# Two of the four low-half pieces of the second weights: from VectorE in front of the expert tiles to GpSimd in attention turns 5 and 7

## The chip, the cores and the metric

The kernel runs on one core of a Trainium2 chip. The time is that of one execution on the device in microseconds (us); of several runs the median is given. The engines are TensorE (PE in the rows, with its weight loads as PEld), VectorE (DVE), ScalarE (ACT), GpSimd (POOL) and SyncE (SP, which issues transfers). Each engine works through its own list of instructions in order and waits for others by semaphores.

## The reference

The input `x` has 32 batches of 256 rows of 128 values. Six vectors for each batch come from a small product, `mod = silu(c) @ wmod`. Then

```python
h = layernorm(x) * (1 + ca) + sa
g, a = sigmoid(h @ Wg.T + bg), sigmoid(h @ Wd.T + bd)
v = h @ Wv.T + bv
x = x + ga * scan(a, (1 - a) * v) * g          # h_t = a_t * h_(t-1) + b_t along a batch
h = layernorm(x) * (1 + cb) + sb
# each row chooses 2 of 8 experts by softmax(h @ gate_w.T + gate_b)
y_e = relu(h @ w1[e] + b1[e]) @ w2[e] + b2[e]   # 128 -> 512 -> 128
x = x + gb * (p1 * y_e1 + p2 * y_e2)
```

The text calls the first half attention and the second half the expert part.

## The kernel before

**Attention** goes in 16 turns over groups of four tiles of 128 rows. In each turn TensorE makes three projections, ScalarE the sigmoids, and VectorE runs `scan(g)`: `u`, two scans `hs`, and `r = tg * hs` (lines 927 to 935). TensorE transposes `r` (line 1332), VectorE adds the residual into `pay` (940) and takes the statistics of the second norm (861) and those of groups six turns ahead (855). At the end of some turns VectorE has the variances of a batch of groups (`variances(n)`, its last result at line 881), and GpSimd makes their scales in `scales(n)` (a power at line 549, then 551 and 553). In between, the rows of a few groups at a time are routed: `choose` and `place_rows` on VectorE end in `idx` (1069), and GpSimd scatters the rows of four tiles per group to DRAM with indirect transfers (`scatter(g)`, line 562), sorted by pair of experts. GpSimd's list is written out by turn: scatters that stand before the scales of the turn, the scales, and scatters behind them. Turn 7 is the first with a scatter, and it stands behind the scales.

**The expert part** reads the sorted rows back in tiles of 256 rows (45 here), each with one pair of experts. To keep precision the products run in fp16 with every operand as a high and a low half: three products for each. The weights come into `w1f` and `w2f` as fp32 during attention. ScalarE makes the high half of the second weights, `w2hi`, in eight copies of 512 columns, one in each of turns 3 to 10 (`w_high`, line 688), and counts them in `w2_hi`. VectorE makes the low half, `w2lo = w2f - w2hi`, in four pieces of 1024 columns (`w_low`, line 1104), after the table of tiles is ready. They stand between the low halves of the first two tiles' inputs, `x_low(0, 0)` and `x_low(0, 1)` (line 1227): the order is the last three pieces of `w1lo`, `x_low(0, 0)`, pieces 0 and 1 of `w2lo`, `x_low(0, 1)`, pieces 2 and 3, `split(0, 0)`.

For each tile TensorE transposes the input (`turn`, line 1439), ScalarE and VectorE make its high and low half, `layer1` multiplies it with both experts' first weights (lines 1453 to 1455), ScalarE applies the relu (`hidden`, 751), VectorE splits the result into halves (`split`, 1234 and 1236; the low halves are written over `w2f`), and `layer2` of the tile before follows (1465 to 1473). SyncE loads the tiles' rows (429, 432), and GpSimd writes the result back with indirect transfers (586). In front of the first `layer2` TensorE waits for `w2_split`, which the last piece of `w2lo` raises, and for `drop_ready`.

Of the kernel before, what the change touches and what calls it, by code (L numbers as in the profile page):

```python
# [18 lines left out]
ALU = mybir.AluOpType  # L19
# [9 lines left out]
H, E = 512, 8  # L29
# [31 lines left out]
NORM2_IN = [()] * 2 + [(g,) for g in range(NG - 5)] + [(NG - 5, NG - 4), (NG - 3,), ()]  # L61
MOD2_IN = [()] * 3 + [(g,) for g in range(NG - 5)] + [(NG - 5, NG - 4), (NG - 3,)]
XN_ACT = 0
WP = 512
PAIRS = E * (E - 1) // 2
TW = 2 * P
# [22 lines left out]
def adaln_moe_kernel(nc, x, Wg, bg, Wv, bv, Wd, bd, gate_w, gate_b, w1, b1, w2, b2, c, wmod, out):  # L89
# [6 lines left out]
    with ExitStack() as ctx:  # L96
        def sb(name, shape, dt=F32):
            return ctx.enter_context(nc.sbuf_tensor(name, shape, dt))

        def sem(name):  # L100
            return ctx.enter_context(nc.semaphore(name))
# [7 lines left out]
        w2hi = sb("w2hi", [P, E * H], F16)  # L109
        w2lo = sb("w2lo", [P, E * H], F16)  # L110
# [18 lines left out]
        w2f = sb("w2f", [P, E * H])  # L129
# [125 lines left out]
        ident_done, iota_done = sem("ident_done"), sem("iota_done")  # L255
        dve_step, act_step, pool_step = sem("dve_step"), sem("act_step"), sem("pool_step")
        setup_pe, setup_dve, setup_act = sem("setup_pe"), sem("setup_dve"), sem("setup_act")
        w1_hi, w2_hi, w1_split, w2_split = sem("w1_hi"), sem("w2_hi"), sem("w1_split"), sem("w2_split")
        gb_ready, gb_copied = sem("gb_ready"), sem("gb_copied")
        var_ready, slow_scales, quick_scales = sem("var_ready"), sem("slow_scales"), sem("quick_scales")  # L260
# [30 lines left out]
        def slot(g):  # L291
            return g % RING
# [31 lines left out]
        def sg_of(g):  # L324
            return [f <= g <= l for f, l in zip(FIRST, LAST)].index(True)
# [28 lines left out]
        def scaled1(eng, g):  # L354
            scaled(eng, [g in first for _, first, _ in BATCHES].index(True))
# [20 lines left out]
        def loop_turns(eng):  # L376
            return eng.value_load(table[3:4, 0:1], min_val=MIN_TURNS, max_val=MAX_TURNS)

        def last_turn(eng):
            return eng.value_load(table[3:4, 1:2], min_val=MIN_TURNS - 1, max_val=MAX_TURNS - 1)  # L380
# [102 lines left out]
        def _(pool):  # L483
# [60 lines left out]
            def scales(n):  # L544

                y, nm = batch_cols(rstd, n), batch_cols(nmr, n)
                var, tot, t, half = (batch_part(x, n) for x in (mhvar, total, newton, root))
                pool.wait_ge(var_ready, sum(k not in QUICK for k in range(n + 1)))
                mark(pool.tensor_tensor(y, var, half, ALU.pow))  # L549
                join()  # L550
                mark(pool.tensor_tensor(t, tot, y, ALU.mult))
                join()
                pool.tensor_scalar(nm, t, -0.5, None, ALU.mult).then_inc(slow_scales, 1)

            def scatter(g):
                sg = sg_of(g)
                pool.wait_ge(idx_ready, sg + 1)
                pool.wait_ge(h2_ready, g + 1)
                pool.wait_ge(gb_copied, g + 1)
                for j in range(GT):  # L560
                    t = g * GT + j
                    pool.indirect_dma_start(sorted_rows, bass.IndirectOffsetOnAxis(idx[:, t:t + 1], 0),  # L562
                                            pay[:, slot(g) * GT + j, :], None).then_inc(
                                                scattered[slot(g)] if sg < NSG - 1 else scattered_late[g - FIRST[sg]], 16)

            for turn in range(NG):
                before, behind = SCATTER_IN.get(turn, ((), ()))
                for g in before:
                    scatter(g)
                for n, (end, _, _) in enumerate(BATCHES):  # L570
                    if end == turn and n not in QUICK:
                        scales(n)
                for g in behind:
                    scatter(g)
# [27 lines left out]
        def _(act):  # L602
# [13 lines left out]
            def normalize(g):  # L616

                after(act, xnT_ready, g - 1)
                scaled1(act, g)
                for j in range(GT - XN_ACT, GT):  # L620
                    t = g * GT + j
                    ins = act.activation(xn[g % 2][:, j * P:(j + 1) * P], xrow(t), ACT.Identity,
                                         bias=nmr[:, t:t + 1], scale=rstd[:, t:t + 1])
                ins.then_inc(xna_ready, 1)

            def modulate(g):
                act.wait_ge(xnT_ready, g + 1)
                after(act, z_ready, 3 * (g - 1))
                for b in range(GB):
                    bb = g * GB + b  # L630
                    ins = act.activation(hT[g % 2][:, b * S:(b + 1) * S], bank[0][:, b * S:(b + 1) * S],  # L631
                                         ACT.Identity, bias=sa[:, bb:bb + 1], scale=ca1[:, bb:bb + 1])
                ins.then_inc(hT_ready, 1)
# [51 lines left out]
            def w_high(n, arrived, f, hi, done):  # L685

                act.wait_ge(arrived[n // 2], 16)
                act.activation(hi[:, n * WP:(n + 1) * WP], f[:, n * WP:(n + 1) * WP], ACT.Copy).then_inc(done, 1)

            NP = E * H // WP  # L690
            if XN_ACT:
                for g in range(2):
                    normalize(g)
            act.wait_ge(setup_dve, DVE_MODA)
            modulate(0)
            if XN_ACT:
                normalize(2)
# [4 lines left out]
            for turn in range(NG):  # L702
                if XN_ACT and turn + 3 < NG:
                    normalize(turn + 3)
# [85 lines left out]
        def _(dve):  # L790
# [118 lines left out]
            def normalize(g):  # L909

                if XN_ACT == GT:
                    return
                after(dve, xnT_ready, g - 1)
                scaled1(dve, g)
                for j in range(GT - XN_ACT):
                    t = g * GT + j
# [184 lines left out]
            def w_low(n, f, hi, lo, done):  # L1101

                piece = slice(n * E * H // 4, (n + 1) * E * H // 4)
                ins = dve.tensor_tensor(lo[:, piece], f[:, piece], hi[:, piece], ALU.subtract)
                if n == 3:
                    ins.then_inc(done, 1)
# [118 lines left out]
            def x_low(it, n):  # L1225
                dve.wait_ge(xh_ready, it * BUFS + (n + 1))
                dve.tensor_tensor(xl[n % 2][:, :], bank[4 + n % 2][:, 0:TW], xh[n % 2][:, :], ALU.subtract
                                  ).then_inc(xl_ready, 1)
# [30 lines left out]
            turns = loop_turns(dve)  # L1259
            dve.wait_ge(w1_hi, E * H // WP)  # L1260
            dve.wait_ge(w2_hi, E * H // WP)
            for n in range(1, 4):
                w_low(n, w1f, w1hi, w1lo, w1_split)
            x_low(0, 0)
            w_low(0, w2f, w2hi, w2lo, w2_split)
            w_low(1, w2f, w2hi, w2lo, w2_split)
            x_low(0, 1)
            w_low(2, w2f, w2hi, w2lo, w2_split)
            w_low(3, w2f, w2hi, w2lo, w2_split)
# [22 lines left out]
        def _(pe):  # L1292
# [142 lines left out]
            def turn(it, n):  # L1435

                pe.wait_ge(x_tile_in[n % BUFS], it * 16 + (n // BUFS * 16 + 16))
                for t in range(HALVES):
                    ins = pe.transpose(bank[4 + n % 2][:, t * P:(t + 1) * P], xin[n % BUFS][:, t, :], ident[:, :])  # L1439
                ins.then_inc(xT_ready, 1)  # L1440

            def experts_of(it, n):
                code = pe.value_load(table[1:2, bass.ds(it * BUFS + n, 1)], min_val=0, max_val=E * E - 1)
                return experts(pe, code)

            def layer1(it, n, ex):
                pe.wait_ge(xl_ready, it * BUFS + (n + 1))
                for e in range(2):
                    after(pe, hf_ready, it * (2 * BUFS) + (2 * n - 1 + e))
                    for cc in range(HC):  # L1450
                        o = bank[2 * e + cc // 2][:, (cc % 2) * TW:(cc % 2 + 1) * TW]
                        whi, wlo = (w[:, bass.ds(ex[e] * H + cc * P, P)] for w in (w1hi, w1lo))
                        pe.matmul(o, whi, xh[n % 2][:, :], start=True, stop=False)  # L1453
                        pe.matmul(o, whi, xl[n % 2][:, :], start=False, stop=False)  # L1454
                        ins = pe.matmul(o, wlo, xh[n % 2][:, :], start=False, stop=True)  # L1455
                    ins.then_inc(hps_ready, 1)
# [34 lines left out]
            for it in range(PEEL):  # L1491
                for k in range(BUFS):
                    turn(it, k + 1)
                    layer1(it, k, now)
                    nxt = experts_of(it, k + 1)
                    if it * BUFS + k == 1:
                        pe.wait_ge(w2_split, 1)
                        pe.wait_ge(drop_ready, 1)
                    if it * BUFS + k >= 1:
                        layer2(it, k - 1, before)  # L1500
                    before, now = now, nxt
                if it == HELD_TURN:
                    last = last_turn(pe)
# [42 lines left out]
```

## Time and profile before

| what | value |
| --- | --- |
| median of 3 runs | 474.19 us (472.45 to 474.27) |
| the profiled execution | 473.98 us, its span 472.2 us |
| mean granted clock of TensorE | 0.913 |
| busy: TensorE, VectorE, ScalarE, GpSimd | 401.5, 420.4, 300.2, 200.2 us |

The profile records one execution. The span is the time from its first to its last recorded instruction, and all times in rows count from the span's start. A row of a timeline gives the start, the busy time, the engine, the line, the operation, the tiles that are written and read, and in brackets how long the engine was idle in front of it and who ended that.

### The profile page before, as it was taken

What the parts mean: (1) busy time and instruction counts of PE and PEld (TensorE: products, weight loads), DVE (VectorE), ACT (ScalarE), POOL (GpSimd) and SP (SyncE); (2) the same over time, 40 slices, a digit from 0 to 9 for tenths busy, and PEclk for the clock granted to TensorE, in tenths of its full rate; (3) what the DMA queues carried; (4) which work ended last, traced back from release to release, by engine and by line L of the source; (5) the groups of instructions that cost most, each with busy time, mean ns of one, the idle gap of its engine ahead of it and who ended that gap; (6) DMA issues with size and microseconds to landing.
All of it is one profiled execution on the core that took longest, in us unless ns stands there. A gap on an engine that the chain in (4) does not pass through costs nothing.

```text
span 472.2 us, 14502 instructions
## 1 busy us (share of the span) xinstructions
PE 401.5 (85%) x4122; PEld 334.7 (71%) x4123; DVE 420.4 (89%) x1160; ACT 300.2 (64%) x746; POOL 200.2 (42%) x225
## 2 busy tenths in 40 slices
PE   2957888898977851799999999999999999999960
PEld 2433656465545740599999999999999888888960
DVE  5889989989968988899999999999999999999970
ACT  1537978888885430467777666677766666666630
POOL 8023330676774677313334333333333333333331
PEclk9989989898896555799999999999999999999995
DMA  7715623553331344513333333333323323223210
GB/s 219 192 55 180 191 98 107 185 204 127 111 130 57 141 152 150 167 48 92 92 92 93 93 90 91 99 86 88 82 77 96 86 79 77 73 71 84 67 43 15
DMA packets 47258, 50.51 MB, mean 107 GB/s; under 512 B 5342, under 2 KB 40879, under 8 KB 47202
## 3 DMA queue, kind: packets, MB, share of 16 engines
q1 hardware_dynamic: 39152, 32.64, 25.3%
q0 software_dynamic: 6976, 16.93, 9.8%
q8 instruction: 30, 0.49, 0.4%
q10 hardware_dynamic: 1074, 0.23, 0.2%
q14 instruction: 26, 0.21, 0.1%
HBM read 26.90 MB, written 24.57 MB: 109 GB/s over the span
## 4 chain that ended last, share of the span: by engine, by line
PE 59%; DVE 18%; issue 8%; POOL 7%; ACT 2%; SPq 2%; DMA 2%; POOLq 0%; ACTq 0%; DVEq 0%
PE bank L1453 8%; PE bank L1470 8%; PE bank L1473 8%; PE bank L1471 8%; PE bank L1455 8%; PE bank L1454 8%; POOL sorted_rows L562 5%; PE bank L1465 2%; PE bank L1439 2%; PE bank L1326 2%; DVE xn L917 2%; DVE st L855 2%; DVE hs L931 2%; DVE u L927 1%; PE bank L1359 1%
## 5 line engine op out<-in xcount | busy, mean ns | idle before, releaser
L586 POOL DMA_INDIRECT out_dram<-tg,midx x90 | 96.7, 1074 | 172.9 <-DVE tg L1255 158.7
L751 ACT ACTIVATE xs<-bank,b1col 128x256 f32<-128x256 f32 x360 | 136.3, 488 | 23.6 <-PE bank L1455 21.7
L1470 PE MATMUL bank<-w2hi,xs 128*128 x720 | 119.3, 219 | 0.8 <-issue 0.8
L1471 PE MATMUL bank<-w2hi,w2f 128*128 x720 | 119.3, 219 | 0.0
L1236 DVE TENSOR_TENSOR w2f<-xs 128x1024 f16<-128x1024 f32 x90 | 110.3, 1225 | 3.1
L1453 PE MATMUL bank<-xh,w1hi 128*128 128x256 f16 x360 | 99.1, 275 | 0.0
L1473 PE MATMUL bank<-w2lo,xs 128*128 x720 | 99.0, 219 | 0.0
L1454 PE MATMUL bank<-xl,w1hi 128*128 128x256 f16 x360 | 99.0, 275 | 0.0
L1455 PE MATMUL bank<-xh,w1lo 128*128 128x256 f16 x360 | 98.9, 275 | 0.0
L562 POOL DMA_INDIRECT sorted_rows<-pay,idx x64 | 66.4, 1038 | 28.3 <-issue 18.7
L1471 PEld LDWEIGHTS bank<-w2hi,w2f 128*128 128x128 f16 x720 | 70.3, 98 | 1.8 <-issue 0.9
L1470 PEld LDWEIGHTS bank<-w2hi,xs 128*128 128x128 f16 x720 | 70.1, 98 | 0.6
L1234 DVE CAST xs<-xs 128x1024 f16<-128x1024 f32 x90 | 62.9, 699 | 5.7 <-ACT xs L751 3.8
L761 ACT ACTIVATE xn<-bank,xs 128x128 f32<-128x128 f32 x90 | 28.2, 363 | 54.0 <-issue 29.3
L1326 PE MATMUL bank<-hT,wT 128*128 128x512 f32 x96 | 60.0, 745 | 2.7 <-ACT hT L631 2.7
L1473 PEld LDWEIGHTS bank<-w2lo,xs 128*128 128x128 f16 x720 | 55.2, 98 | 0.0
L549 POOL TENSOR_TENSOR rstd<-mhvar,root 128x16 f32<-128x16 f32 (+2 forms) x9 | 21.7, 2415 | 57.9 <-DVE mhvar L881 57.8
L1453 PEld LDWEIGHTS bank<-xh,w1hi 128*128 x360 | 35.4, 98 | 5.3 <-issue 0.7
L1455 PEld LDWEIGHTS bank<-xh,w1lo 128*128 x360 | 35.5, 99 | 4.5
L1454 PEld LDWEIGHTS bank<-xl,w1hi 128*128 x360 | 35.5, 99 | 4.3
L1326 PEld LDWEIGHTS bank<-hT,wT 128*128 128x128 f32 x96 | 19.0, 226 | 16.7 <-issue 12.0
L1247 DVE SCALAR_TENSOR_TENSOR hT<-bank,xs,xn 128x128 f32<-128x128 f32 x90 | 27.1, 343 | 1.4 <-ACT xn L761 1.4
(230 smaller groups left out, 666.2 us busy)
## 6 DMA issues: line engine op xcount, KB each, us to landing
xs<-sorted_rows SPq DMA_DIRECT2D x45, 260.0 KB, 2.8
sorted_rows<-padt SPq DMA_DIRECT2D x10, 582.0 KB, 5.3
xs<-sorted_rows SPq DMA_DIRECT2D x45, 128.0 KB, 2.7
w2f<-in_L_ffn_w_dram SPq DMA_DIRECT2D x4, 512.0 KB, 3.7
xs<-in_L_ffn_w_dram SPq DMA_DIRECT2D x4, 512.0 KB, 4.1
xs<-in_L_attn_x_dram SPq DMA_DIRECT2D x3, 512.0 KB, 8.4
out_dram<-tg,midx POOLq DMA_INDIRECT x90, 3.0
sorted_rows<-pay,idx POOLq DMA_INDIRECT x64, 2.8
```

The costliest lines, as they stand in the source:

```text
L562: pool.indirect_dma_start(sorted_rows, bass.IndirectOffsetOnAxis(idx[:, t:t + 1], 0), pay[:, slot(g) * GT + j, :], None).then_inc(scattere ...
L586: pool.indirect_dma_start(out_rows, bass.IndirectOffsetOnAxis(midx[k][:, t:t + 1], 0), yout[k][:, t, :], None, bounds_check=TOK - 1, oob_i ...
L751: ins = act.activation(hf[e][:, cc, :], bank[2 * e + cc // 2][:, (cc % 2) * TW:(cc % 2 + 1) * TW], ACT.Relu, bias=b1col[:, bass.ds(ex[e] * ...
L1234: dve.tensor_copy(hh[n % 2][e][:, :, :], hf[e][:, :, :]).then_inc(hh_ready, 1)
L1236: dve.tensor_tensor(hl[n % 2][e][:, :, :], hf[e][:, :, :], hh[n % 2][e][:, :, :], ALU.subtract).then_inc(hl_ready, 1)
L1326: pe.matmul(bank[1 + i][:, :], wT[:, i, :], hT[g % 2][:, :], start=True, stop=True).then_inc(z_ready, 1)
L1453: pe.matmul(o, whi, xh[n % 2][:, :], start=True, stop=False)
L1454: pe.matmul(o, whi, xl[n % 2][:, :], start=False, stop=False)
L1455: ins = pe.matmul(o, wlo, xh[n % 2][:, :], start=False, stop=True)
L1470: pe.matmul(o[t], hh[n % 2][e][:, cc, t * P:(t + 1) * P], whi, start=False, stop=False)
L1471: pe.matmul(o[t], hl[n % 2][e][:, cc, t * P:(t + 1) * P], whi, start=False, stop=False)
L1473: ins = pe.matmul(o[t], hh[n % 2][e][:, cc, t * P:(t + 1) * P], wlo, start=False, stop=(cc == HC - 1 and t == HALVES - 1))
```

## The change

Pieces 0 and 1 of `w2lo` leave VectorE's list between `x_low(0, 0)` and `x_low(0, 1)`. GpSimd makes them instead, at the head of turns 5 and 7 of its list, in front of the scales of these turns, as soon as ScalarE has made two copies for each piece. A new semaphore counts them, and TensorE waits for it in front of the first `layer2`.

```diff
+W2_POOL_IN = (5, 7)
...
+        w2_split_pool = sem("w2_split_pool")
...
+            def w2_low(n):
+
+                piece = slice(n * E * H // 4, (n + 1) * E * H // 4)
+                pool.wait_ge(w2_hi, 2 * n + 2)
+                pool.tensor_tensor(w2lo[:, piece], w2f[:, piece], w2hi[:, piece], ALU.subtract).then_inc(w2_split_pool, 1)
+
             for turn in range(NG):
                 before, behind = SCATTER_IN.get(turn, ((), ()))
                 for g in before:
                     scatter(g)
+                if turn in W2_POOL_IN:
+                    w2_low(W2_POOL_IN.index(turn))
                 for n, (end, _, _) in enumerate(BATCHES):
                     if end == turn and n not in QUICK:
                         scales(n)
...
             x_low(0, 0)
-            w_low(0, w2f, w2hi, w2lo, w2_split)
-            w_low(1, w2f, w2hi, w2lo, w2_split)
             x_low(0, 1)
             w_low(2, w2f, w2hi, w2lo, w2_split)
             w_low(3, w2f, w2hi, w2lo, w2_split)
...
                         pe.wait_ge(w2_split, 1)
+                        pe.wait_ge(w2_split_pool, len(W2_POOL_IN))
                         pe.wait_ge(drop_ready, 1)
```

## Rows read from the trace of the kernel before

**Rows 1.** The page's chain that ended last, share of the span by engine.
```profile
PE 59%; DVE 18%; issue 8%; POOL 7%; ACT 2%; SPq 2%; DMA 2%; POOLq 0%; ACTq 0%; DVEq 0%
```
**Rows 2.** Windows: length, busy time of PE, PEld, DVE, ACT, POOL; clock, DMA.
```profile
212.00:230.00 18.00, 18.00 (x245) 17.07 (x243) 17.35 (x33) 12.87 (x37) 6.16 (x6) 1.00 0.34 91
```
**Rows 3.** Timeline of VectorE at the first expert tiles.
```profile
190.98 0.42 DVE L1227 TENSOR_TENSOR xl<-bank,xh 128x256 f16<-128x256 f32 x1 [1.23 <-ACT xh L740]
191.32 2.35 DVE L1104 TENSOR_TENSOR w2lo<-w2f,w2hi 128x1024 f16<-128x1024 f32 x2
193.59 0.42 DVE L1227 TENSOR_TENSOR xl<-bank,xh 128x256 f16<-128x256 f32 x1
...
196.69 0.69 DVE L1234 CAST xs<-xs 128x1024 f16<-128x1024 f32 x1 [0.41 <-ACT xs L751]
```
**Rows 4.** Timeline of ScalarE at the first expert tiles.
```profile
192.37 0.38 ACT L740 ACTIVATE xh<-bank 128x256 f16<-128x256 f32 x1 [1.42 <-PE bank L1439]
195.09 1.57 ACT L751 ACTIVATE xs<-bank,b1col 128x256 f32<-128x256 f32 x4 [2.33 <-PE bank L1455]
```
**Rows 5.** The chain in order of time, first expert tiles and 439 us: start, length, what.
```profile
193.99 2.83 DMA xs<-sorted_rows
196.87 0.44 PE bank L1439 x2
...
200.11 0.25 issue
...
439.05 0.22 issue
```
**Rows 6.** Timeline of ScalarE in attention, the second and fourth copy of `w2hi`.
```profile
59.03 0.64 ACT L688 ACTIVATE w2hi<-w2f 128x512 f16<-128x512 f32 x1
...
75.64 0.65 ACT L688 ACTIVATE w2hi<-w2f 128x512 f16<-128x512 f32 x1
```
**Rows 7.** Timeline of GpSimd, the scales of turns 5 and 7.
```profile
64.48 3.30 POOL L549 TENSOR_TENSOR rstd<-mhvar,root 128x16 f32<-128x16 f32 x1 [11.17 <-DVE mhvar L881]
...
84.64 3.37 POOL L549 TENSOR_TENSOR rstd<-mhvar,root 128x16 f32<-128x16 f32 x1 [15.81 <-DVE mhvar L881]
```
**Rows 8.** Groups of GpSimd by shape: count, busy us, mean ns, idle before.
```profile
L514 POOL CAST row_mid<-drop 128x256 f32<-128x256 int32 x1 | 0.4, 397 | 0.1
...
L532 POOL TENSOR_TENSOR off_of<-dir_of,q_iota 128x28 f32<-128x28 f32 x1 | 0.3, 253 | 0.1
L536 POOL TENSOR_TENSOR off_of<-off_of,low_of 128x28 f32<-128x28 f32 x1 | 0.2, 242 | 0.1
...
L551 POOL TENSOR_TENSOR newton<-total,rstd 128x4 f32<-128x4 f32 x2 | 0.4, 202 | 0.2
```
**Rows 9.** Timeline of all engines at the start of the kernel.
```profile
6.59 0.86 POOL L524 TENSOR_SCALAR row_mid<-row_mid 128x256 f32<-128x256 f32 x1
...
6.93 0.15 DVE L877 SCALAR_TENSOR_TENSOR diff<-diff 128x4 f32<-128x4 f32 x1
...
7.91 0.21 DVE L899 TENSOR_TENSOR diff<-diff,mhvar 128x4 f32<-128x4 f32 x1
```
**Rows 10.** Timeline of VectorE in turns 5, 6 and 7 of attention.
```profile
59.69 0.69 DVE L935 TENSOR_TENSOR r<-tg,hs 128x512 f32<-128x512 f32 x1
...
66.33 0.69 DVE L935 TENSOR_TENSOR r<-tg,hs 128x512 f32<-128x512 f32 x1
...
69.91 0.69 DVE L940 TENSOR_TENSOR pay<-bank,xs 128x512 f32<-128x512 f32 x1 [1.19 <-PE bank L1332]
...
75.69 1.27 DVE L931 TENSOR_TENSOR_SCAN hs<-a,u 128x256 f32<-128x256 f32 x2
...
77.00 0.69 DVE L935 TENSOR_TENSOR r<-tg,hs 128x512 f32<-128x512 f32 x1
```
**Rows 11.** Timeline of GpSimd, scatters of turns 8 and 10.
```profile
93.50 0.96 POOL L562 DMA_INDIRECT sorted_rows<-pay,idx  x1 [0.30 <-ACT pay L670]
...
110.83 1.26 POOL L562 DMA_INDIRECT sorted_rows<-pay,idx  x1 [2.26 <-DVE idx L1069]
```

## The prediction

> **What bounds the kernel now.** I read the chain of waits first. By engine it is mostly TensorE, with VectorE and GpSimd behind it [rows 1]. The kernel has an attention part (to about 176 us), a short part that builds the table of expert tiles, and 45 expert tiles from about 190 us on. In the expert part TensorE is busy for the whole of 212 to 230 us at full granted clock [rows 2]: whatever starts those tiles later makes the end later, and nothing that VectorE saves there counts unless TensorE waited for it. So two places have to be read: the first expert tiles, where the change takes work away, and turns 5 and 7 of attention, where it puts work.
>
> VectorE's order of work in the first place is the low half of tile 0's input (190.98), two pieces of `w2lo` (191.32 to 193.59), the low half of tile 1's input (193.59), two more pieces, and the split of tile 0's hidden layer at 196.69 [rows 3]. That last row is the one to see: VectorE stood idle for 0.41 us in front of it, waiting for ScalarE's relu. ScalarE's first four relus run from 195.09 to 196.66, released by TensorE [rows 4]. VectorE was early already with all four pieces on its list.
>
> **The change, part by part.** *Removed: two pieces on VectorE.* They are 2.35 us of busy time and hold up the next instruction by 2.27 us (191.32 to 193.59) [rows 3]. Without them tile 1's low half would start when ScalarE's high half is there, at 192.37 + 0.38 = 192.75 [rows 4], instead of 193.59, so 0.84 us earlier; the two remaining pieces would end about 195.4 instead of 196.28 (0.41 us before the split). Who gains? Tile 1's first layer needs that low half, but TensorE begins tile 1 at 196.87, after the landing of tile 2's rows (the transfer that starts at 193.99 and takes 2.83) [rows 5], three microseconds after the low half was ready. The second layer of tile 0 starts at 200.36, behind 0.25 us of issue [rows 5], and needs the split, which starts when the relu ends, at 196.66, in either kernel. So the 2.27 us turn into idle time in front of 196.69, and the gain is 0. If the cover were gone (VectorE last to arrive) it would be worth 2.27 us; that is the bound on the other side.
>
> *Added: one wait on TensorE*, for the new semaphore, before tile 0's second layer. GpSimd's pieces are over 110 us old by then, so only the instruction costs. The gap there is 0.25 us with two such waits in it, and 0.22 us at a later tile without them [rows 5]: 0.015 us each, 0.02 taken, between 0 and 0.25.
>
> *Added: two subtractions of 128x1024 on GpSimd.* The trace has none of this size there. Rows of smaller ones bound it. The cast of 128x256 took 397 ns; four times its elements, less the 0.2 us that its small instructions need, is 0.2 + 4 x 0.2 = 1.0 us: one input only, so a lower end [rows 8]. The scalar operation on 128x256 took 0.86 us [rows 9]; four of them are 3.4 us, the upper end. The nearest in kind is the operation on two tensors of 128x28 in 253 and 242 ns; over the 202 ns of the 128x4 one that is some 1.9 ns for an element, and 0.2 + 1020 x 1.9 ns = 2.1 us, which I take [rows 8].
>
> When do they run? Each waits for two of ScalarE's copies to fp16. The second copy ends at 59.03 + 0.64 = 59.67, the fourth at 75.64 + 0.65 = 76.29 [rows 6]; with at most the 0.3 us that GpSimd needed after a ScalarE signal at 93.5 [rows 11] they start at 59.97 and 76.59. Queued behind them are the scales of turns 5 and 7, and behind the latter all scatters. GpSimd sat idle for 11.17 and 15.81 us before those scales, which start at 64.48 and 84.64 on a VectorE result [rows 7]. Even 3.4 us end at 63.4 and 80.0. So GpSimd's own queue is not delayed: 0, with 1.1 and 4.6 us to spare. SyncE's queue issues and waits as before, and no DMA is added or moved.
>
> *What the pieces do to VectorE beside them* is the real unknown, because VectorE leads the chain in these turns. Bound below: 0. Above: an instruction of VectorE is held for the rest of the piece. Turn 7 is the delicate place: the scan ends at 75.69 + 1.27 = 76.96, and `r` starts at 77.00 [rows 10], right in the piece's 76.6 to 78.7. From `r` on nothing absorbs a delay: the chain runs on VectorE itself, ScalarE hands over to GpSimd at 93.5, and GpSimd's scatters from 110.83 on wait 2.26 us for VectorE's `idx` [rows 11]. In turn 5 a delay is absorbed: `r` has started at 59.69 before the piece does, and in turn 6 `r` is done at 67.02 while VectorE then sits idle for 1.19 us until TensorE's transposes let it go on at 69.91 [rows 10]: up to 1.19 us of a delay end there.
>
> Which value? The nearest row is a GpSimd operation that reads a tensor of 128x256 from 6.59 to 7.45. VectorE's two-tensor instruction at 6.93 started and ended inside it in 0.15 us, its usual time. One that starts together with a GpSimd instruction, at 7.91, took 0.21 instead of some 0.16 [rows 9]. So a price of 0.05 us for an instruction that meets one, and no holding. Scan, `r` and one more meet the piece in turn 7: 3 x 0.05 = 0.15 us.
>
> The Trainium skill (SBUF — State Buffer, section Who interferes with whom) says otherwise: a VectorE instruction with two inputs in SBUF and a GpSimd instruction that reads SBUF exclude each other, and the one that comes second waits for the whole of the first. The row at 6.93 speaks against that for four elements; no row here shows it for long operands. By the rule `r` would wait for the piece, which is the first rival below. The same skill (GPSIMD Engine Reference, section Elementwise — side-by-side cycle accounting) gives 4497 ns for a two-tensor add of 2048 elements; half of it, 2.25 us, is an estimate from that page, and the sum by it would not differ.
>
> **Sum.** 473.98 (the profiled execution; its span 472.2 and 1.78 around it) - 0 + 0.02 + 0.15 + 0 = 474.15. The profiled execution is 0.21 below the median of the runs, 474.19, so the median I expect is 474.4.
>
> **The rivals.** *VectorE is held by the piece in turn 7 (slower).* `r` cannot start before the piece is through. The piece, itself held by the scan until 76.96, takes 2.1 us, and `r` starts at 79.06 instead of 77.00: 2.06 us on the path, plus 0.02, on 474.19: 476.3. With 1.0 us for the piece it is 475.2, with 3.4 it is 477.6. It passes 0.5% (2.37 us, about what a measurement of this kernel can tell from no change) when a piece takes more than 2.4 us. For it: both instructions read two long operands, and `r` starts within the piece. Against it: the row at 6.93, and the scales of 64.48, 3.3 us long [rows 7], during which the scan and `r` of turn 6 (66.33) kept their 0.69 us [rows 10]; those read only 16 elements.
>
> *The freed 2.27 us reach TensorE (faster).* 474.19 - 2.27 = 471.9, just under 0.5%. For it: the pieces do stand in front of tile 1's low half. Against it: the idle 0.41 us at 196.69 and the transfer from 193.99 [rows 3, 5]. It decides only if ScalarE or the transfer moved earlier too, which nothing here does.
>
> *The pieces are late and GpSimd becomes the bound.* Should a piece be broken up again and again by VectorE and last over 8 us, turn 7's scales would be late; GpSimd's next 2.26 us of waiting [rows 11] take that up first. At 12 us it would cost about 2 us. I give it 0.02.
>
> **How the numbers follow.** Hidden on both sides: 0.62, with 473.4 to 475.2 as its own range (the median can land a microsecond off: the three runs shown span 472.45 to 474.27). Held in turn 7: 0.29, of which a bit under half has pieces above 2.4 us. Faster: 0.07, of which half passes 0.5% with the spread of the runs. So faster 0.04, slower 0.14 (0.12 + 0.02), within 0.5% 0.82. The range takes in the rival up to pieces of about 3 us, and below the hidden case a part of the gain: 472.6 to 477.2.
>
> **What would show it.** In the changed profile: two GpSimd subtractions of 1 to 3.4 us from about 60.0 and 76.6; turn 5's and 7's scales still released by VectorE; `r` of turn 7 at 77.0 to 77.2 (held: about 79), and all rows after it shifted by what it lost; tile 1's low half about 0.8 us earlier against tile 0's, VectorE idle for longer than 0.41 us in front of the first split, and the interval from the table to tile 0's second layer unchanged. Wrong would be a piece much longer than 3.4 us, `r` held, or the first relu no longer being what the split waits for.

## The result and the profile after

The changed kernel takes 478.70 us (median of 10 runs, 477.83 to 482.05); the kernel before, run beside it, 474.23 (10 runs, 472.45 to 475.33). The ratio is 1.0108, 95% interval 1.0082 to 1.0134: about 1% slower, outside the predicted range. Two later comparisons of the same pair gave 1.0070 and 1.0087 (below). The profiled execution took 477.01 us, with a span of 475.2 at a mean granted clock of 0.915 (before 473.98, 472.2, 0.913). Lines on VectorE and TensorE are shifted by some 10 in the new file (the scan is L941, `r` L945, `xn` L927, a low half L1114); GpSimd's pieces are L572.

GpSimd in turns 5 and 7, from its timeline (start, length, line, operation, idle time before it and what ended that):

```profile
59.51 2.62 POOL L572 TENSOR_TENSOR w2lo<-w2f,w2hi 128x1024 f16<-128x1024 f32 x1 [6.44 <-ACT w2hi L698]
66.04 3.31 POOL L551 TENSOR_TENSOR rstd<-mhvar,root 128x16 f32<-128x16 f32 x1 [3.91 <-DVE mhvar L891]
75.81 2.12 POOL L572 TENSOR_TENSOR w2lo<-w2f,w2hi 128x1024 f16<-128x1024 f32 x1 [5.41 <-ACT w2hi L698]
86.73 3.38 POOL L551 TENSOR_TENSOR rstd<-mhvar,root 128x16 f32<-128x16 f32 x1 [8.80 <-DVE mhvar L891]
```

The pieces last what was forecast (2.1 us), start where they should, and the scales behind them still wait for VectorE (3.91 and 8.80 us of idle time before them). Now VectorE in the same stretches, from its timeline; it answers to [rows 10]:

```profile
59.45 0.69 DVE L945 TENSOR_TENSOR r<-tg,hs 128x512 f32<-128x512 f32 x1
60.05 2.92 DVE L927 TENSOR_SCALAR xn<-xs,rstd,nmr 128x128 f32<-128x128 f32 x4
...
70.20 0.68 DVE L950 TENSOR_TENSOR pay<-bank,xs 128x512 f32<-128x512 f32 x1
...
75.26 0.69 DVE L937 SCALAR_TENSOR_TENSOR u<-a,vs 128x512 f32<-128x512 f32 x1
75.98 3.08 DVE L941 TENSOR_TENSOR_SCAN hs<-a,u 128x256 f32<-128x256 f32 x2
79.10 0.69 DVE L945 TENSOR_TENSOR r<-tg,hs 128x512 f32<-128x512 f32 x1
```

The scan's two halves took 1.27 us before and take 3.08; the four `xn` behind `r` (the first norm of a later group: rows times a scale, plus an offset) take 2.92. Before, they took 1.11:

```profile
60.30 1.11 DVE L917 TENSOR_SCALAR xn<-xs,rstd,nmr 128x128 f32<-128x128 f32 x4
```

Each time it is 1.81 us more. The source view of those two lines gives one instruction's shortest, median and longest time in ns:

```profile
L927 DVE TENSOR_SCALAR xn<-xs,rstd,nmr x4: 333/334/2158, 60.1 to 62.6; 128x128 f32<-128x128 f32 x4
L941 DVE TENSOR_TENSOR_SCAN hs<-a,u x2: 658/1578/2499, 76.0 to 78.4; 128x256 f32<-128x256 f32 x2
```

It is one instruction in each turn: the first `xn` takes 2158 ns instead of 334 and ends at 62.21, 0.08 us after the piece (59.51 + 2.62 = 62.13); the first half of the scan takes 2499 instead of the 692 of before and ends at 78.48, 0.55 after the piece's 77.93. Their neighbours keep their times. The holding goes the other way too: the piece of turn 5 arrived 0.06 us behind `r`, and is 0.50 us longer than the other.

At the first expert tiles, VectorE's timeline answers to [rows 3]:

```profile
193.22 0.42 DVE L1237 TENSOR_TENSOR xl<-bank,xh 128x256 f16<-128x256 f32 x1 [1.48 <-ACT xh L750]
195.15 0.42 DVE L1237 TENSOR_TENSOR xl<-bank,xh 128x256 f16<-128x256 f32 x1 [1.50 <-ACT xh L750]
195.49 2.35 DVE L1114 TENSOR_TENSOR w2lo<-w2f,w2hi 128x1024 f16<-128x1024 f32 x2
199.05 0.69 DVE L1244 CAST xs<-xs 128x1024 f16<-128x1024 f32 x1 [1.21 <-ACT xs L761]
```

Two pieces are gone, tile 1's low half comes 1.93 us after tile 0's instead of 2.61, and the split still waits for ScalarE's relu, now for 1.21 us instead of 0.41. What VectorE was spared became idle time.

Where did the 3.0 us between the two spans arise? By the starts of landmarks: `r` of turn 5 is 0.24 us earlier than before (59.69 to 59.45). From it to `u` of turn 7 takes 15.81 us instead of 15.28 (+0.53); from that `u` to `r` of turn 7 3.84 instead of 2.03 (+1.81); from there to the table 107.84 instead of 107.95 (-0.11); from the table to the transposes of tile 0 5.14 instead of 4.89 (+0.25), from those to its second layer 11.53 instead of 10.52 (+1.01), and the rest 271.59 instead of 271.84 (-0.25). The 1.01 us is TensorE's clock, in the first layer. Windows of 5 us, each from about 5 us behind the transposes of tile 0 (columns as in [rows 2]), before and after:

```profile
195.00:200.00 5.00, 4.80 (x38) 3.48 (x36) 4.52 (x6) 4.54 (x13) 0.00 (x0) 0.93 0.37 87
```

```profile
197.00:202.00 5.00, 4.78 (x31) 3.50 (x29) 3.15 (x4) 3.55 (x10) 0.00 (x0) 0.69 0.35 102
```

The granted clock is 0.93 in the one and 0.69 in the other: after the change TensorE, busy in both, rose from its lower level (1.2 GHz) to its upper one (2.4) later. The second execution of the changed kernel that was profiled took 10.44 us for this stretch, so that microsecond belongs to the execution and not to the change.

### The profile page after: what moved, and what is told of

Its sections match the earlier page's. It is cut to its first block, busy times and chain, and to the rows that moved or that the text cites. A ratio compares the mean times of both kernels' runs of the same rounds, so it can differ in the third digit from the quotient of the medians.

```text
span 475.2 us, 14503 instructions
## 1 busy us (share of the span) xinstructions
PE 401.0 (84%) x4122; PEld 335.2 (71%) x4123; DVE 421.8 (89%) x1158; ACT 299.7 (63%) x746; POOL 204.7 (43%) x227
## 4 chain that ended last, share of the span: by engine, by line
PE 59%; DVE 19%; issue 8%; POOL 7%; ACT 2%; DMA 1%; SPq 1%; POOLq 0%; ACTq 0%; DVEq 0%
PE bank L1478 8%; PE bank L1461 8%; PE bank L1479 8%; PE bank L1481 8%; PE bank L1463 8%; PE bank L1462 8%; POOL sorted_rows L564 5%; DVE xn L927 2%; PE bank L1473 2%; PE bank L1447 2%; DVE st L865 2%; PE bank L1334 2%; DVE hs L941 2%; DVE u L937 1%; DVE st L871 1%
## 5 line engine op out<-in xcount | busy, mean ns | idle before, releaser
L1334 PE MATMUL bank<-hT,wT 128*128 128x512 f32 x96 | 56.6, 707 | 2.2 <-ACT hT L641 2.2
```

Of the source, the lines that this page charges most:

```text
L1334: pe.matmul(bank[1 + i][:, :], wT[:, i, :], hT[g % 2][:, :], start=True, stop=True).then_inc(z_ready, 1)
```

## The experiments

All ratios are against the kernel before, run on the same chip beside the experiment; the diffs are against the changed kernel. A single profiled execution shows which instruction is held; what a version costs is read from the ratios, since attention as a whole moves by a microsecond or two between executions (last section).

**1. The changed kernel again (same_again, third_time).** No edit.

> The changed kernel as it is, for a second trace and five more pairs of times. Held theory (each GpSimd piece keeps one VectorE instruction waiting for 1.8 us; turn 7's wait is on the path, about a third of turn 5's too): again a scan of about 2.5 us in turn 7 and an xn of about 2.2 us in turn 5, the table of tiles 2.0 us later than before, and the time 3 to 5 us above before. Head theory (the loss comes from the first expert tiles, where VectorE's list is shorter): the table only a little later, most of the 3 to 5 us lost after it.

Measured: 1.0070 (1.0039 to 1.0101), 477.88 against 473.68. The four `xn` again 2.92 us, the scan 3.08.

> The changed kernel once more, as it is, to size it. If the two holds are its whole cost: 1.81 us in turn 7 and 0.53 to 1.81 in turn 5, together 2.34 to 3.62 us of 474.2, a ratio of 1.0049 to 1.0076, as the second comparison gave (1.0070). If about a microsecond more is lost somewhere behind attention in most executions, as the first comparison suggests (1.0108), the ratio is 1.0085 or more. In the profile: xn of turn 5 at 2.92 us for four, the scan of turn 7 at 3.08 for two halves; from the table to the first tile's second layer 15.6 to 16.7 us (15.41 in the kernel before).

Measured: 1.0087 (1.0055 to 1.0120), 477.36 against 474.22; `xn` 2.93, scan 3.08; from the table to the second layer 15.66. The mean of the three ratios is 1.0088, 4.2 us. The two holds at full size, 3.62 us (1.0076), lie within two of the three intervals and just under the first; 0.6 to 1.9 us remain, by the size of turn 5's, that no row accounts for.

**2. No piece in the turns, none at the tiles (zero_early, zero_again).** The two pieces are neither made by GpSimd in the turns nor by VectorE between the tiles: the kernel leaves out the low half of these weights. GpSimd writes zeros there, about 12 us into the kernel; apart from that, only the removal is left.

```diff
             pool.memset(cnti[:, 0:1], 0).then_inc(iota_done, 1)
+            pool.memset(w2lo[:, 0:E * H // 2], 0.0).then_inc(w2_split_pool, len(W2_POOL_IN))
...
-                if turn in W2_POOL_IN:
-                    w2_low(W2_POOL_IN.index(turn))
```

> Pieces 0 and 1 are not computed at all: GpSimd writes zeros there at the start of the kernel (12 us), so the low half of the second weights of four experts is left out. VectorE's list at the first tiles is that of the changed kernel, attention is that of before. Held theory: the same as before within 0.5 us, which also says that the removed pieces gave no gain. Head theory: as slow as the changed kernel. Gain theory (the removal is worth something and the holds hide it): up to 2.3 us faster than before.

> The kernel without pieces 0 and 1 (zeros written early; the low half of the second weights of four experts is left out) once more, since its first comparison left between 0.8 us gained and 2.6 us lost open. No gain and no loss from the shorter list at the first tiles: within 0.7 us of before. If the shorter list itself costs something: 1 us above before again.

Measured: 1.0018 (0.9983 to 1.0054) and 1.0006 (0.9978 to 1.0033). The removed work is worth nothing that can be measured. VectorE's row at the first split shows the relu still last, from the second of these:

```profile
201.99 0.69 DVE L1243 CAST xs<-xs 128x1024 f16<-128x1024 f32 x1 [1.21 <-ACT xs L760]
```

From the table to tile 0's second layer these two took 15.75 and 15.69 us, two profiles of the kernel before 15.41 and 15.58: no gain there either. But the zeros aren't free in every execution. In the second profile they met four `xn` of an early turn, which took 2.49 us instead of 1.11 (timelines of GpSimd and VectorE); in the first they met none:

```profile
11.63 1.80 POOL L545 MEMSET w2lo<- 128x2048 f16 x1
```

```profile
11.60 2.49 DVE L926 TENSOR_SCALAR xn<-xs,rstd,nmr 128x128 f32<-128x128 f32 x4
```

So the two ratios alone could hide a gain of about a microsecond; that the gain is 0 rests on the rows at the tiles.

**3. The kernel before against itself (before_again).**

> The kernel before against itself, for a second trace of it and to see what the comparison gives for no change at all: 1.000 within 0.003. In its trace: scan of turn 7 at 1.27 us, xn of turn 5 at 1.1 us; if TensorE's four projections in front of turn 6's transposes run at full clock, VectorE has no idle time in turn 6, and the stretch from r of turn 5 to u of turn 7 is 14.0 us instead of 15.3.

Measured: 0.9989 (0.9962 to 1.0016). Its profiled execution has the 1.19 us of idle time in turn 6 [rows 10], and the four projections on TensorE ahead of it, in full:

```profile
68.12 3.52 PE L1326 MATMUL bank<-hT,wT 128*128 128x512 f32 x4
...
72.27 0.69 DVE L940 TENSOR_TENSOR pay<-bank,xs 128x512 f32<-128x512 f32 x1 [1.19 <-PE bank L1332]
```

**4. One turn at a time (turn5_only, turn7_only).** The other piece goes back to VectorE between the tiles.

```diff
-W2_POOL_IN = (5, 7)
+W2_POOL_IN = (5,)
...
             x_low(0, 0)
+            w_low(1, w2f, w2hi, w2lo, w2_split)
```

> Only piece 0 goes to GpSimd, in turn 5; piece 1 stays on VectorE. Held theory: xn of turn 5 is held for about 1.8 us, some 1.2 of it ends in VectorE's idle time of turn 6, so 0.5 to 0.8 us above before. Head theory: half of the list is moved, so about half of the changed kernel's loss, 2 us or more.

Measured: 1.0046 (1.0017 to 1.0075), which is 0.8 to 3.6 us and more than the 0.5 to 0.8 that was expected of a held `xn`. `xn` of turn 5 is held (2.92), the scan of turn 7 is not (1.27). The time alone would also suit a loss at the first tiles; part 2 speaks against that.

```diff
-W2_POOL_IN = (5, 7)
+W2_POOL_IN = (7,)
...
-                    w2_low(W2_POOL_IN.index(turn))
+                    w2_low(1)
...
             x_low(0, 0)
+            w_low(0, w2f, w2hi, w2lo, w2_split)
```

> Only piece 1 goes to GpSimd, in turn 7; piece 0 stays on VectorE. Held theory: the scan or r of turn 7 is held for 1.8 to 2.1 us with nothing to absorb it, so 1.8 to 3 us above before, and more than with turn 5 alone. Head theory: the same as with turn 5 alone.

Measured: 1.0049 (1.0012 to 1.0086), 477.04 against 473.68. `xn` of turn 5 takes 1.11; the scan is held, from the timelines of VectorE and GpSimd:

```profile
75.88 3.16 DVE L941 TENSOR_TENSOR_SCAN hs<-a,u 128x256 f32<-128x256 f32 x2
...
76.15 2.34 POOL L572 TENSOR_TENSOR w2lo<-w2f,w2hi 128x1024 f16<-128x1024 f32 x1 [5.85 <-ACT w2hi L698]
```

The two ratios can't be told apart (each is uncertain by some 0.3%), and 0.46% + 0.49% = 0.95% is about the whole. So turn 5, where the prediction had the delay absorbed, does cost time. The same profile shows why. TensorE's projections in turn 6 (timeline), and the window of 64 to 70 us (columns as in [rows 2]), first of the kernel before, then with turn 7 alone:

```profile
65.75 3.55 PE L1326 MATMUL bank<-hT,wT 128*128 128x512 f32 x4
```

```profile
64.00:70.00 6.00, 6.00 (x24) 3.46 (x24) 4.71 (x17) 4.85 (x12) 4.19 (x3) 0.72 0.48 170
```

```profile
67.23 1.98 PE L1335 MATMUL bank<-hT,wT 128*128 128x512 f32 x4
```

```profile
64.00:70.00 6.00, 5.18 (x29) 3.41 (x28) 5.86 (x24) 6.00 (x15) 3.88 (x3) 1.00 0.57 187
```

In the one TensorE was busy for the whole window at a mean clock of 0.72 and the four matmuls took 3.55 us; in the other it was at full clock and they took 1.98. VectorE's 1.19 us of idle time is the wait for the former. Without it, the stretch from `r` of turn 5 to `u` of turn 7 takes 13.99 us; with it, 15.28; with the held `xn` it took 15.81 to 15.82 in all four profiles that have a whole piece beside `xn`. So against an execution with the slow matmuls the hold costs 15.82 - 15.28 = 0.54 us, and against one without them 15.82 - 13.99 = 1.83, all of it. Of the six profiles with nothing beside turn 5 four show them and two don't; the four (before, before_again, zero_early, zero_again) are those with no piece in either turn, the two (turn7_only, doubled) have one that starts only after this stretch. In the three profiles of the changed kernel the four matmuls took 1.98 or 1.99 us, in turn5_only 3.00. How often the kernel before is without them can't be told from two profiles.

**5. A piece twice as long (doubled).** One instruction over 2048 columns in turn 7.

```diff
-W2_POOL_IN = (5, 7)
+W2_POOL_IN = (7,)
...
-                piece = slice(n * E * H // 4, (n + 1) * E * H // 4)
-                pool.wait_ge(w2_hi, 2 * n + 2)
+                piece = slice(0, E * H // 2)
+                pool.wait_ge(w2_hi, 4)
```

> Both pieces in one GpSimd instruction of 128x2048 in turn 7, nothing in turn 5. Held theory, whole instruction: the instruction takes about 4.2 us and the scan or r of turn 7 waits for nearly all of it, 3.8 to 4.1 us, without cover: 3.8 to 5 us above before, and xn of turn 5 keeps 1.1 us. If a wait had an upper limit near the 1.8 us seen so far: a scan of about 2.5 us again, and 2 us above before.

Measured: 1.0124 (1.0092 to 1.0157). From the timelines:

```profile
75.57 5.09 DVE L941 TENSOR_TENSOR_SCAN hs<-a,u 128x256 f32<-128x256 f32 x2
...
75.83 4.28 POOL L572 TENSOR_TENSOR w2lo<-w2f,w2hi 128x2048 f16<-128x2048 f32 x1 [5.84 <-ACT w2hi L698]
```

The scan loses 5.09 - 1.27 = 3.82 us: twice the work in the piece, about twice the hold, and no fixed price for a meeting. The time is up by 5.9 us (4.4 to 7.4), more than the hold and more than was expected.

**6. The same work in eight instructions (small_parts).**

```diff
-                pool.tensor_tensor(w2lo[:, piece], w2f[:, piece], w2hi[:, piece], ALU.subtract).then_inc(w2_split_pool, 1)
+                step = E * H // 4 // 8
+                for part in range(8):
+                    cols = slice(piece.start + part * step, piece.start + (part + 1) * step)
+                    ins = pool.tensor_tensor(w2lo[:, cols], w2f[:, cols], w2hi[:, cols], ALU.subtract)
+                ins.then_inc(w2_split_pool, 1)
```

> Each of the two GpSimd pieces is cut into eight instructions of 128x128. Whole-instruction theory (an instruction of VectorE that meets a GpSimd instruction waits for all of that one): no single wait is longer than about 0.5 us, VectorE gets in between two parts, so the scan of turn 7 loses some 0.3 to 1.0 us instead of 1.8; the time 0.5 to 2.5 us above before. Sharing theory (the two engines share one read path as long as GpSimd has elements left, in whatever parts): the same 1.8 us in turn 7 or more, for eight parts take longer, and the changed kernel's 3 to 5 us.

Measured: 1.0046 (1.0016 to 1.0076). GpSimd now takes 4.33 us in turn 7 for what took 2.12. VectorE loses 0.49 on the four `xn` of turn 5 and 0.30 on the scan, and since the eight parts last beyond the scan, 0.54 more on the instructions behind it (from `r` of turn 7 to the next `idx` 7.13 us instead of 6.59):

```profile
74.61 4.33 POOL L575 TENSOR_TENSOR w2lo<-w2f,w2hi 128x128 f16<-128x128 f32 x8 [5.41 <-ACT w2hi L702]
```

```profile
60.15 1.60 DVE L931 TENSOR_SCALAR xn<-xs,rstd,nmr 128x128 f32<-128x128 f32 x4
...
74.77 1.57 DVE L945 TENSOR_TENSOR_SCAN hs<-a,u 128x256 f32<-128x256 f32 x2
```

So the hold is by the instruction: VectorE gets its turn between two of them. The holds fall from at most 3.62 to 0.49 + 0.30 + 0.54 = 1.33 us, the ratio from 1.0088 to 1.0046, about 2 us.

**7. Only one input on GpSimd (one_input).** VectorE makes all four pieces between the tiles as before; GpSimd casts in the same places.

```diff
-                pool.tensor_tensor(w2lo[:, piece], w2f[:, piece], w2hi[:, piece], ALU.subtract).then_inc(w2_split_pool, 1)
+                pool.tensor_copy(w2lo[:, piece], w2f[:, piece]).then_inc(w2_split_pool, 1)
...
+            dve.wait_ge(w2_split_pool, len(W2_POOL_IN))
...
             x_low(0, 0)
+            w_low(0, w2f, w2hi, w2lo, w2_split)
+            w_low(1, w2f, w2hi, w2lo, w2_split)
```

> All four pieces on VectorE as before; at the places of the two pieces GpSimd makes a plain conversion of the same 128x1024 (one input), which VectorE overwrites later, so the result is complete. Held theory with reading as the cause: GpSimd needs about 1.0 us each time and the scan of turn 7 and xn of turn 5 wait for most of that, some 0.8 us each; time 0.5 to 1.5 us above before. If only a two-input GpSimd instruction holds VectorE: both keep their 1.27 and 1.1 us, time as before.

Measured: 1.0048 (1.0025 to 1.0071), with the removal undone, so that the two casts and what they meet are left, and one wait on VectorE for pieces that are long done. In turn 7, GpSimd and VectorE:

```profile
75.51 1.05 POOL L572 CAST w2lo<-w2f 128x1024 f16<-128x1024 f32 x1 [5.39 <-ACT w2hi L698]
...
75.70 1.99 DVE L941 TENSOR_TENSOR_SCAN hs<-a,u 128x256 f32<-128x256 f32 x2
```

The cast ends at 76.56, and the scan loses 1.99 - 1.27 = 0.72; `xn` in turn 5 loses 0.72 as well (1.83 instead of 1.11). One input on GpSimd's side is enough.

**8. GpSimd only writes (write_only).** As 7, with two memsets of 128x1024 in place of each cast.

```diff
-                pool.tensor_tensor(w2lo[:, piece], w2f[:, piece], w2hi[:, piece], ALU.subtract).then_inc(w2_split_pool, 1)
+                pool.memset(w2lo[:, E * H // 2 + piece.start:E * H // 2 + piece.stop], 0.0)
+                pool.memset(w2lo[:, piece], 0.0).then_inc(w2_split_pool, 1)
```

> All four pieces on VectorE as before; at the places of the two pieces GpSimd only writes zeros (two fills of 128x1024 each time, about 1.9 us together), which VectorE overwrites later. Held theory with reading as the cause: the scan of turn 7 keeps its 1.27 us for two; what happens to xn of turn 5, which has one tensor input, is open. Time as before within 1 us. If GpSimd's occupation itself is the cause: the scan and xn lose up to 1 us or more each.

Measured: 1.0033 (1.0004 to 1.0062), 0.2 to 2.9 us. In turn 7 the first memset lies across the scan's second half:

```profile
76.92 0.95 POOL L572 MEMSET w2lo<- 128x1024 f16 x1 [7.00 <-ACT w2hi L699]
```

```profile
60.86 1.63 DVE L928 TENSOR_SCALAR xn<-xs,rstd,nmr 128x128 f32<-128x128 f32 x4
...
76.26 1.27 DVE L942 TENSOR_TENSOR_SCAN hs<-a,u 128x256 f32<-128x256 f32 x2
...
78.18 0.66 DVE L928 TENSOR_SCALAR xn<-xs,rstd,nmr 128x128 f32<-128x128 f32 x1
```

The scan keeps its 1.27 us beside the memset of 76.92 to 77.87. But `xn`, which reads one tensor, is held: 1.63 instead of 1.11 for four in turn 5, 0.66 instead of 0.34 for one in turn 7. Two kinds of VectorE instruction are exposed, to two kinds of GpSimd work.

**9. The piece beside the statistics (turn5_stats).** One piece, in turn 5, started only when `pay` of the turn is done; the other on VectorE.

```diff
-W2_POOL_IN = (5, 7)
+W2_POOL_IN = (5,)
...
                 pool.wait_ge(w2_hi, 2 * n + 2)
+                pool.wait_ge(x1_ready, 6)
...
             x_low(0, 0)
+            w_low(1, w2f, w2hi, w2lo, w2_split)
```

> Piece 0 in turn 5 again, but started when the residual of turn 5 is there, so that it runs beside eight statistics instructions of VectorE (1.65 us, one input each); piece 1 on VectorE. Theory that it depends on the kind of the VectorE instruction: no statistics row is lengthened, at most the small two-input differences behind them wait some 0.5 us, xn keeps 1.1 us for four, and the time is that of before within 1 us. Theory that any VectorE instruction is held: a statistics row of about 2 us, and the time as with turn 5 alone, 0.5 to 2 us above before.

Measured: 1.0022 (0.9998 to 1.0045). From the timelines of GpSimd and VectorE:

```profile
62.41 2.13 POOL L573 TENSOR_TENSOR w2lo<-w2f,w2hi 128x1024 f16<-128x1024 f32 x1 [8.85 <-DVE pay L951]
```

```profile
62.30 0.87 DVE L872 BATCH_NORM_STATS2 st<-pay 128x6 f32<-128x128 f32 x4
63.09 0.86 DVE L866 BATCH_NORM_STATS2 st<-xs 128x6 f32<-128x128 f32 x4
63.98 0.60 DVE L881 TENSOR_TENSOR diff<-st 128x16 f32<-128x16 f32 x1
```

The eight statistics run through the piece without loss. The first instruction with two inputs behind them, of 16 elements, takes 0.60 instead of 0.19 and ends when the piece does (64.54): held by 0.41, small as it is. No version can win, since the removal is worth nothing; of the places that were tried for a piece this one has the lowest ratio, though its interval overlaps that of turn 5 alone.

## Why the prediction was wrong

**Right: the gain of 0.** Without the two pieces the time was 1.0018 and 1.0006 of that before; VectorE's 2.27 us became idle time in front of the split (0.41 to 1.21 us) and of tile 1's low half.

**Right: the pieces' length and start, the scales, and nothing against TensorE's wait.** 2.12 us against 2.1; starts of 59.51 and 75.81 against 59.97 and 76.59, since ScalarE's copies came a little earlier and GpSimd needed less than the 0.3 us allowed; 3.91 and 8.80 us left in front of the scales. TensorE's added wait is too short to see: in same_again, which has it, the second layer starts 0.03 us behind the last matmul of the first. The early start mattered in one way: in turn 7 the piece came ahead of the scan's first half, so the scan and not `r` was held.

**Wrong, the step that failed: "So a price of 0.05 us for an instruction that meets one, and no holding."** It was taken from one row, a VectorE instruction of 4 elements inside a GpSimd operation [rows 9], and carried to operands of 256 and 512. In place of 0.15 us for three meetings the runs show one held instruction for each piece, for about what is left of the piece: 1.81 us beside 2.12, 3.82 beside 4.28, 0.72 beside 1.05, and 1.33 in all with eight parts each. Whoever comes second waits, and a wait on VectorE is on the path here.

The row itself was a matter of when, not of size. In turn7_only the same instruction came 0.08 us behind the start of the same GpSimd operation, instead of 0.34 as at 6.93, and took 0.33 us instead of 0.15 (timelines of GpSimd and VectorE):

```profile
6.59 0.86 POOL L526 TENSOR_SCALAR row_mid<-row_mid 128x256 f32<-128x256 f32 x1
```

```profile
6.67 0.33 DVE L887 SCALAR_TENSOR_TENSOR diff<-diff 128x4 f32<-128x4 f32 x1
```

It was through at 7.00, 0.45 us before the operation's recorded end. So this operation held VectorE at its start and no longer later on, and the one row that "no holding" rests on came too late to see it.

The Trainium skill states this rule (SBUF — State Buffer, section Who interferes with whom): one shared pair of ports, taken whole by the first that comes; two SBUF inputs on VectorE collide with GpSimd's reads, not with its writes alone. The scan agrees on both counts, at 3.08 us beside the subtraction and 1.27 beside the memset. The same section counts `tensor_scalar` among the operations that, with fitting operands, can take both ports and so collide with any GpSimd work; `xn` is one, and agrees (0.52 and 0.32 us lost beside memsets). The prediction had the rule and ranked one row of four elements above it; it also read it for `r` alone, and did not see that `xn` is exposed with a single input.

In how long the pair is taken, "the whole instruction" by that section of the Trainium skill, the traces differ, if the recorded instruction is meant. GpSimd's power in the scales is an operation of 3.30 us with two inputs, of 16 elements [rows 7]. The scan that began 0.55 us into it, before the change, lost nothing:

```profile
65.03 1.27 DVE L931 TENSOR_TENSOR_SCAN hs<-a,u 128x256 f32<-128x256 f32 x2
```

`r` at 66.33 kept its 0.69 us as well [rows 10], as the prediction noted. A hold that lasts only while GpSimd moves its operands would fit this and the operation at 6.59; no run tests it.

**Wrong, the second step: "In turn 5 a delay is absorbed."** It rested on `r` having started before the piece, with nothing exposed behind it, and on 1.19 us of idle time in turn 6. Behind `r` stands `xn`, which is held. And the idle time isn't there each time that this stretch of code runs: it is there when TensorE's four projections run at the lower clock (3.52 to 3.59 us) and gone when they run at the upper (1.98). With turn 5 alone the cost is 1.0046, by its interval at least 0.8 us.

**The rivals.** The first one, VectorE held by the piece in turn 7, named the mechanism and its size there: 2.08 us more forecast, 1.0049 or 2.3 us (0.6 to 4.1) measured with that piece alone. It had half of the places, and it was the scan that waited and not `r`. With the measured terms the prediction's sum reads 473.98 - 0 + 0.02 + 1.81 + 0.53 to 1.81 = 476.3 to 477.6; the profiled execution took 477.01, the medians were 478.7, 477.9 and 477.4. "From `r` on nothing absorbs a delay" can't be checked by a single profile, since TensorE's clock moves that stretch by more (below); the ratio with turn 7 alone, 1.0049, gives no sign of any. The gain of 471.9 and the late pieces did not come.

**What stays open.** The three comparisons average 4.2 us, the holds add up to 2.3 to 3.6. With the doubled piece the gap is clear of the noise: 5.9 us (4.4 to 7.4) against a hold of 3.82. Parts 6 and 7 cost 2.2 and 2.3 us for holds of 1.33 and 1.44, which their intervals allow. The profiles can't settle it: the three of the changed kernel show executions of 477.01, 475.23 and 475.90 us, all below their medians (478.70, 477.88, 477.36), and that of doubled 476.69 against 478.09. More or longer stretches of TensorE at its lower clock, set off by the shifted work, would fit; it is not shown. The mean granted clock of the timed executions was 0.912 and 0.910 with the change, 0.913 and 0.914 without (same_again and third_time), too small a difference to show it.

## What to carry to other kernels

Work given to GpSimd is free only if VectorE, for as long as it lasts, runs instructions that don't collide with it: look up every VectorE instruction in that stretch, with its inputs, and charge the first one that collides with the rest of the piece. One row in which two instructions overlap without loss proves little: here it depended on a quarter of a microsecond. Before costing a move, ask what the removed work was worth: here 0, so that any price made it a loss. An idle gap in one profile absorbs a delay only if it is there in every execution; read TensorE's granted clock in the stretch that ends the gap.

## What was not expected of the hardware

A GpSimd memset, which reads nothing, held VectorE's one-tensor `xn` by 0.52 us in turn 5 and 0.32 in turn 7, while the two-input scan beside it lost nothing.

TensorE's clock moves attention by microseconds between executions, in places that differ. Windows of 8 us, 16 us behind `r` of turn 7, in the kernel before and in turn5_stats:

```profile
93.00:101.00 8.00, 7.19 (x32) 4.50 (x31) 6.22 (x36) 6.86 (x15) 5.96 (x7) 0.79 0.64 220
```

```profile
92.41:100.41 8.00, 6.85 (x37) 4.45 (x36) 7.64 (x41) 8.00 (x18) 6.17 (x7) 1.00 0.64 227
```

TensorE was busy for 7.19 and 6.85 of 8 us, at granted clocks of 0.79 and 1.00, and VectorE did 36 instructions in the one and 41 in the other. From `r` of turn 7 to the second `idx` behind it, the one that the scatter at 110.83 waits for [rows 11], the kernel before took 33.37 us and turn5_stats 31.75, with small_parts 35.41, of which 0.54 are holds (its clock was 0.61 in the 8 us ahead of the same window): a spread of some 3 us where the change itself is worth 4. Within one kernel, the three profiles of the changed one, it was 33.36, 32.01 and 32.40; the two of the kernel before agree (33.37 and 33.38).
